# Complex rotations made of three real products, with sums and splits on GpSimd

## What was changed

A rotation is made of three real products of 256 columns: k = re (Wr + Wi), (re + im) Wi and (re - im) Wr. Then R = k - (re + im) Wi and I = k - (re - im) Wr.

- GpSimd adds Wr and Wi of each tile (1024 columns) and makes the low part of the sum; ScalarE makes the high part. GpSimd also makes the low parts of the tiles int 4 to 7 (2048 columns each), and weighs the states of the first half.
- VectorE makes re - im and re + im from the output projection and their low parts; ScalarE makes their high parts. The negations on ScalarE are gone.
- ScalarE copies k from PSUM (`keep_real`); VectorE subtracts the other bank from it into z (`combine`); ScalarE squares z from SBUF.
- VectorE's splits of the tiles int 0 to 3 and ScalarE's splits stand at other places in their programs. TensorE begins with the k of rotations 0 and 1.

```diff
+SUM_HI_KB = (209, 161, 113, 129, 165, 161, 133, 165)
+SUM_LO_KB = (215, 98, 117, 133, 215, 98, 117, 215)
...
+                def sum_weights(t):
+                    s = at("int", t)
+                    both = raw[:, s % RING, :].rearrange("p (k r d) -> p k r d", k=DK, r=2)
+                    pool.wait_ge(raw_in[s % RING], 16 * (s // RING + 1))
+                    nc.gpsimd.tensor_tensor(ws_raw[t][:, :, :], both[:, :, 0, :], both[:, :, 1, :], ALU.add).then_inc(ws_done, 1)
+
+                def split_sum(t):
+                    pool.wait_ge(ws_hi_done, t + 1)
+                    nc.gpsimd.tensor_tensor(ws_lo[t][:, :, :], ws_raw[t][:, :, :], ws_hi[t][:, :, :].bitcast(F32),
+                                            ALU.subtract).then_inc(ws_lo_done, 1)
+
+                def split(s):
+                    pool.wait_ge(hi_done, s + 1)
+                    nc.gpsimd.tensor_tensor(w_lo[:, s % RING, :], raw[:, s % RING, :], w_hi[:, s % RING, :].bitcast(F32),
+                                            ALU.subtract).then_inc(lo_done, 1)
+
+                sum_weights(0)
                 pool.wait_ge(scores_done, DK)
                 nc.gpsimd.memset(wide_t[:, :, :, :], 0.0).then_inc(wide_zeroed, 1)
 
                 nc.gpsimd.memset(ones[:, :], 1.0).then_inc(ones_set, 1)
                 nc.gpsimd.memset(spare, 1.0).then_inc(spare_set, 1)
+
+                pool.wait_ge(enc_done, 4)
+                sum_weights(1)
+                split_sum(0)
+                split_sum(1)
+
+                pool.wait_ge(o_done, DK)
+                sum_weights(2)
+                sum_weights(3)
+                split_sum(2)
+                split_sum(3)
+                pool.wait_ge(ws_used, 1)
+                sum_weights(4)
+                pool.wait_ge(ws_used, 2)
+                sum_weights(5)
+                split_sum(4)
+                split_sum(5)
+                pool.wait_ge(lo_done, at("int", 4))
+                split(at("int", 4))
+                split(at("int", 5))
+                pool.wait_ge(ws_used, 3)
+                sum_weights(6)
+                pool.wait_ge(ws_used, 5)
+                sum_weights(7)
+                split_sum(6)
+                split(at("int", 6))
+                split_sum(7)
+                split(at("int", 7))
+                for n in range(NT):
+                    pool.wait_ge(weighted, weights_done(0, n))
+                    nc.gpsimd.tensor_tensor(z[0][:, n, :, :], z[0][:, n, :, :],
+                                            weight[0][:, n, :].unsqueeze(1).broadcast_to([P, 2, HALF]),
+                                            ALU.mult).then_inc(applied[0], 1)
...
-                def split_attended(r):
+                def split_real():
                     for mt in range(DK):
-                        act.wait_ge(o_done, DK * r + mt + 1)
-                        act.activation(a_hi[:, r, :, mt, :], ps[:, 4 * r + mt, :].rearrange("p (n b) -> p n b", n=NT),
-                                       ACT.Identity, bias=o_bias[:, r, mt:mt + 1]).then_inc(a_hi_done, 1)
-
-                def negate(n):
-
-                    act.activation(neg_hi[:, n, :, :], a_hi[:, 1, n, :, :].bitcast(F32), ACT.Identity,
-                                   scale=-1.0).then_inc(neg_done, 1)
-                    act.activation(neg_lo[:, n, :, :], a_lo[:, 1, n, :, :].bitcast(F32), ACT.Identity,
-                                   scale=-1.0).then_inc(neg_done, 1)
+                        act.wait_ge(o_done, mt + 1)
+                        act.activation(plus_raw[:, :, mt, :], ps[:, mt, :].rearrange("p (n b) -> p n b", n=NT),
+                                       ACT.Identity, bias=o_bias[:, 0, mt:mt + 1]).then_inc(real_kept, 1)
+                        act.activation(a_hi[:, 0, :, mt, :], ps[:, mt, :].rearrange("p (n b) -> p n b", n=NT),
+                                       ACT.Identity, bias=o_bias[:, 0, mt:mt + 1]).then_inc(a_hi_done, 1)
+
+                def split_both(mt):
+                    act.wait_ge(both_raw, 2 * mt + 1)
+                    act.activation(a_hi[:, 1, :, mt, :], minus_raw[:, :, mt, :], ACT.Identity).then_inc(minus_hi_done, 1)
+                    act.wait_ge(both_raw, 2 * mt + 2)
+                    act.activation(plus_hi[:, :, mt, :], plus_raw[:, :, mt, :], ACT.Identity).then_inc(plus_hi_done, 1)
+
+                def split_sum(t):
+                    act.wait_ge(ws_done, t + 1)
+                    act.activation(ws_hi[t][:, :, :], ws_raw[t][:, :, :], ACT.Identity).then_inc(ws_hi_done, 1)
+
+                def keep_real(*some):
+                    for t in some:
+                        act.wait_ge(ws_used, t + 1)
+                        act.activation(unit[t // NT][:, t % NT, 0, :], ps[:, t % 4, 0:HALF], ACT.Copy).then_inc(kept, 1)
 
                 def take(t):
...
-                    act.wait_ge(ready, t + 1)
-                    both = ps[:, t % 4, :].rearrange("p (r d) -> p r d", r=2)
-                    act.activation(unit[:, c, n, :, :], both, ACT.Square).then_inc(squares, 1)
-                    act.activation(z[:, c, n, :, :], both, ACT.Copy).then_inc(free, 1)
+                    act.wait_ge(free, t + 1)
...
+                    act.activation(unit[c][:, n, :, :], z[c][:, n, :, :], ACT.Square).then_inc(squares, 1)
...
+                act.wait_ge(turned, 2 * (P // QUAD))
+                split_sum(0)
+                split_mixed(0)
+                split_mixed(1)
+                split(at("int", 3))
+                split_mixed(2)
+                split_mixed(3)
+                split_sum(1)
+                split_real()
+                split_both(0)
+                split_sum(2)
+                split_both(1)
+                split_sum(3)
                 split(at("int", 4))
+                split_both(2)
 
                 act.wait_ge(spare_set, 1)
                 act.activation(spare[:, 0:1], spare[:, 1:2], ACT.Abs_reciprocal_sqrt).then_inc(spare_set, 1)
-                split_attended(1)
-                act.wait_ge(a_lo_done, 2 * DK)
-                negate(0)
-                negate(1)
-                negate(2)
+                split_both(3)
+                keep_real(0, 1)
+                split(at("int", 5))
+                split_sum(4)
                 take(0)
...
+                def split_real():
                     for mt in range(DK):
-                        dve.wait_ge(a_hi_done, DK * r + mt + 1)
-                        dve.scalar_tensor_tensor(
-                            out=a_lo[:, r, :, mt, :], in0=ps[:, 4 * r + mt, :].rearrange("p (n b) -> p n b", n=NT),
-                            scalar=o_bias[:, r, mt:mt + 1], in1=a_hi[:, r, :, mt, :].bitcast(F32),
-                            op0=ALU.add, op1=ALU.subtract).then_inc(a_lo_done, 1)
+                        dve.wait_ge(a_hi_done, mt + 1)
+                        dve.tensor_tensor(a_lo[:, 0, :, mt, :], plus_raw[:, :, mt, :], a_hi[:, 0, :, mt, :].bitcast(F32),
+                                          ALU.subtract).then_inc(a_lo_done, 1)
+
+                def minus_and_plus(mt):
+
+
+                    re, im = plus_raw[:, :, mt, :], ps[:, 4 + mt, :].rearrange("p (n b) -> p n b", n=NT)
+                    bias = o_bias[:, 1, mt:mt + 1]
+                    dve.wait_ge(real_kept, mt + 1)
+                    dve.wait_ge(o_done, DK + mt + 1)
+                    dve.scalar_tensor_tensor(out=minus_raw[:, :, mt, :], in0=re, scalar=bias, in1=im,
+                                             op0=ALU.subtract, op1=ALU.subtract).then_inc(both_raw, 1)
+                    dve.scalar_tensor_tensor(out=re, in0=re, scalar=bias, in1=im, op0=ALU.add,
+                                             op1=ALU.add).then_inc(both_raw, 1)
+                    dve.wait_ge(minus_hi_done, mt + 1)
+                    dve.tensor_tensor(a_lo[:, 1, :, mt, :], minus_raw[:, :, mt, :], a_hi[:, 1, :, mt, :].bitcast(F32),
+                                      ALU.subtract).then_inc(minus_lo_done, 1)
+                    dve.wait_ge(plus_hi_done, mt + 1)
+                    dve.tensor_tensor(plus_lo[:, :, mt, :], plus_raw[:, :, mt, :], plus_hi[:, :, mt, :].bitcast(F32),
+                                      ALU.subtract).then_inc(plus_lo_done, 1)
+
+                def combine(t):
+
+                    c, n = divmod(t, NT)
+                    dve.wait_ge(kept, t + 1)
+                    dve.wait_ge(ready, t + 1)
+                    dve.tensor_tensor(z[c][:, n, :, :], unit[c][:, n, 0, :].unsqueeze(1).broadcast_to([P, 2, HALF]),
+                                      ps[:, 4 + t % 4, :].rearrange("p (r d) -> p r d", r=2),
+                                      ALU.subtract).then_inc(free, 1)
...
-                split_mixed(0)
-                split_mixed(1)
-                split(at("int", 0), at("int", 1))
-                split_mixed(2)
-                split_mixed(3)
-                split(at("int", 2), at("int", 3))
-                split_attended(0)
-                split(at("int", 4))
```

(168 more changed lines are left out.)

9 lines of the change are left out of this document (2 added, 7 removed).

## What the kernel has to compute

```python
R = einsum('bnd,ned->bne', attn_r, int_Wr) - einsum('bnd,ned->bne', attn_i, int_Wi)
I = einsum('bnd,ned->bne', attn_r, int_Wi) + einsum('bnd,ned->bne', attn_i, int_Wr)
phase = arctan2(Ii * Rj - Ri * Ij, Ri * Rj + Ii * Ij)      # every pair i, j of the 4 states
f = cos(phase) * strength[..., None]
sup_r = einsum('bijd,bjd->bd', f, R)
sup_i = einsum('bijd,bjd->bd', f, I)
```

## Baseline

| | before |
|---|---|
| measured, median of 3 | 419.18 us (417.39 to 432.3) |
| profiled execution, own time | 417.86 us |
| its span, slowest core (all cores 409.9 to 416.1) | 416.1 us |
| busy share of the span: TensorE, VectorE, ScalarE, GpSimd | 94%, 70%, 65%, 5% |
| rotations on TensorE, from the end of the output projection to the first transposed state | about 325.6 to 370.6 us |
| granted TensorE clock, 290 to 417 us | 1.00 |

### Its profile

One profiled execution on the slowest core, in us unless ns is written; L12 is line 12 of the kernel. 1 busy time (PEld: TensorE's weight loads), 2 busy tenths in 40 slices (PEclk: granted clock), 3 DMA queues, 4 the chain that ended last, 5 costly groups with the idle time before them and its releaser, 6 DMA issues.

```text
span 416.1 us, 5246 instructions; the slowest of 8 cores (409.9 to 416.1 us)
## 1 busy us (share of the span) xinstructions
PE 389.4 (94%) x2197; PEld 318.1 (76%) x2197; DVE 291.8 (70%) x275; ACT 271.2 (65%) x293; POOL 19.6 (5%) x23
## 2 busy tenths in 40 slices
PE   2889799899998999998999799999999999999997
PEld 1556467687786877877888688788887899999986
DVE  2487468778977789697646686557799478979330
ACT  4465555899668997777844895387596776353123
POOL 3003500000000000000000000021000000000000
PEclk9999999899998999999999999999999999999999
DMA  7999999999999999999599931053203347991000
GB/s 202 322 334 315 309 335 328 334 326 322 335 341 330 332 332 325 340 325 339 176 265 332 338 120 45 14 191 102 102 2 101 115 189 254 329 337 42 0 2 1
DMA packets 14665, 95.50 MB, mean 230 GB/s; under 512 B 1767, under 2 KB 1800, under 8 KB 3496
## 3 DMA queue, kind: packets, MB, share of 16 engines
q1 hardware_dynamic: 14354, 94.90, 69.3%
q0 software_dynamic: 288, 0.27, 0.4%
HBM read 95.09 MB, written 0.08 MB: 229 GB/s over the span
## 4 chain that ended last, share of the span: by engine, by line
PE 53%; DMA 22%; ACT 14%; DVE 8%; issue 1%; SPq 1%
DMA raw<-w_stream 22%; ACT w_hi L364 9%; PE ps L961 5%; PE ps L962 5%; PE ps L963 5%; DVE w_lo L635 5%; PE ps L1008 5%; PE ps L967 5%; PE ps L968 4%; PE ps L969 4%; PE ps L1185 3%; PE ps L983 3%; PE ps L1003 3%; PE ps L1005 3%; ACT h L389 3%; DVE m_lo L710 3%
## 5 line engine op out<-in xcount | busy, mean ns | idle before, releaser
L635 DVE TENSOR_TENSOR w_lo<-raw,w_hi 128x2048 fp32r<-128x2048 f32 x79 | 180.2, 2290 | 58.9 <-ACT w_hi L364 58.6
L364 ACT ACTIVATE w_hi<-raw 128x2048 fp32r<-128x2048 f32 x79 | 151.7, 1926 | 65.8 <-DMA raw<-w_stream 65.5
L1008 PE MATMUL ps<-w_lo,x_hi 128*128 128x512 f32 x124 | 36.1, 414 | 5.0 <-DVE w_lo L635 4.7
L1003 PE MATMUL ps<-w_hi,x_hi 128*128 128x512 f32 x124 | 35.6, 410 | 3.9 <-ACT w_hi L364 3.9
L1008 PE MATMUL ps<-w_lo,h_hi 128*128 128x512 f32 x128 | 35.4, 398 | 2.6 <-DVE w_lo L635 2.6
L1003 PE MATMUL ps<-w_hi,h_hi 128*128 128x512 f32 x128 | 35.4, 399 | 0.0
L1005 PE MATMUL ps<-w_hi,h_lo 128*128 128x512 f32 x128 | 34.7, 394 | 0.0
L1008 PEld LDWEIGHTS ps<-w_lo,x_hi 128*128 128x128 f32 x124 | 21.8, 189 | 16.2 <-DVE w_lo L635 12.7
L1005 PE MATMUL ps<-w_hi,x_lo 128*128 128x512 f32 x124 | 33.6, 393 | 0.0
L1003 PEld LDWEIGHTS ps<-w_hi,x_hi 128*128 128x128 f32 x124 | 22.8, 192 | 13.2 <-ACT w_hi L364 7.7
L1008 PEld LDWEIGHTS ps<-w_lo,h_hi 128*128 128x128 f32 x128 | 23.3, 188 | 9.5 <-DVE w_lo L635 5.0
(11 more groups left out here) (177 smaller groups left out, 611.3 us busy)
## 6 DMA issues: line engine op xcount, KB each, us to landing
raw<-w_stream SPq DMA_DIRECT2D x79, 1024.0 KB, 12.0
head_top_x<-w_stream SPq DMA_DIRECT2D x4, 1024.0 KB, 10.3
head_meas<-w_stream SPq DMA_DIRECT2D x2, 1024.0 KB, 10.1
x_raw<-xT SPq DMA_DIRECT2D x4, 256.0 KB, 11.7
raw<-w_stream SPq DMA_DIRECT2D x4, 256.0 KB, 6.8
head_x<-xT SPq DMA_DIRECT2D x1, 1024.0 KB, 7.8
head_post<-w_stream SPq DMA_DIRECT2D x1, 1024.0 KB, 13.1
head_top_z<-w_stream SPq DMA_DIRECT2D x1, 1024.0 KB, 11.7
```

The source lines that it names most:

```text
L364: act.activation(w_hi[:, s % RING, :], raw[:, s % RING, :], ACT.Identity).then_inc(hi_done, 1)
L635: dve.tensor_tensor(w_lo[:, s % RING, :], raw[:, s % RING, :], w_hi[:, s % RING, :].bitcast(F32), ALU.subtract).then_inc(lo_done, 1)
L1003: pe.matmul(ps[:, base + j, :], hi[:, k, :], wh[:, j * BANK:(j + 1) * BANK], start=k == 0, stop=False)
L1008: last = pe.matmul(ps[:, base + j, :], hi[:, k, :], wl[:, j * BANK:(j + 1) * BANK], start=False, stop=False)
```

## A guess before measuring

The prediction took TensorE, never idle, and VectorE, nearly as full, to end the rotation stage together. GpSimd's 35 us would cost VectorE 23, waits absorb some 10, the stage end 13 us later: 432 us, range 416 to 446.

## Timing with the edit

The kernel now needs 8.1% more time.

The changed kernel took 451.84 us (median of 6 runs, 449.71 to 463.16) against 418.28 us for the kernel before beside it: a ratio of 1.0811, with a 95% interval of 1.0772 to 1.0849. It is about 34 us slower. Two of the six executions of each kernel ran in a slower state, so the ratio uses the other four: 449.71 to 452.1 us after, 416.1 to 419.18 us before.

A forecast was written before the change was run, and what follows sets the result against it.

The forecast's parts named there:

- TensorE's saving of 10.7 us: Rotation stage: thirty-six matmuls of 256 columns take 4.3 us per rotation against 5.62, so eight rotations save about 10.7 us.
- VectorE gains nothing of its own: Rotation stage, VectorE's work: splits and a multiply dropped save 9.2 us, against 10.2 us added by joining products from PSUM.
- The third product starts about where it did: Start of the rotations on TensorE: standing behind two products of the real part, the third product starts about when it did.
- GpSimd's time: Rotation stage: sums, low parts, splits and multiplies on GpSimd come to about 35 us, estimated from two small additions.
- The last rotations wait for GpSimd: End of the rotation stage: the last rotations wait for GpSimd's work of about 35 us.
- Two thirds of GpSimd's time lost on VectorE: Rotation stage: VectorE loses two thirds of GpSimd's time, 23 us on 35, judged from a clamp of 0.92 against 0.43 us.
- Waits absorb some 10 us: Rotation stage: VectorE's present waits of about 7 us and shorter waits for TensorE absorb some 10 of 23 us lost.
- the prediction's own sum: Rotation stage: 23 us lost on VectorE, some 10 absorbed by waits, so the stage ends 13 us later.
- The prediction's rival: Rotation stage: engines collide seldom, GpSimd stays ahead, VectorE drops some 6 us of waits: 413 us; chances 0.10 faster, 0.17 within 2%.

## Review

### Why the prediction was right in direction and far too small

**Main cause.** GpSimd's new operations read SBUF (the on-chip memory that holds the tiles), and while one runs a VectorE operation with two inputs in SBUF stands still: the `factor` operation on 256 columns took 4.72 us beside a GpSimd split and 0.43 us alone, while the join of a rotation, with one input in PSUM, kept its 0.67 us beside the same splits. VectorE lost 39.9 us, nearly all of it in this way, and the kernel became about 34 us slower (451.84 against 418.28 us). With GpSimd's operations replaced by fills of about the same length that read nothing, all waits kept, VectorE's loss fell to 1.9 us and the kernel took 423.34 us, 1.0102 times the kernel before (0.9996 to 1.0207) where the change had made it 1.0811. So roughly seven eighths of the slowdown is this collision, and by the interval at least three quarters.

**TensorE's saving of 10.7 us: true as work, but none of it reached the end.** 256 columns went by in 0.12 us at the full clock, as was reckoned. But VectorE is nearly as full as TensorE in this stage. The three products with sums left out and GpSimd idle in the rotations took 420.74 us, ratio 1.0081 (1.0048 to 1.0115), with TensorE waiting 7.3 us for VectorE's low parts. VectorE had some 9 us more to do in that run, so what fewer columns alone would bring was not measured. The prediction said that VectorE gains nothing of its own, and that held: each operation of the stage taken at its shortest length, VectorE's work from the first rotation to the last weighted state came to 48.6 us before and 47.2 us after.

**"The third product starts about where it did": wrong.** Standing behind two products of the real part, it was to find its inputs ready. But TensorE stood 11.0 us for VectorE's low parts of re - im and re + im. GpSimd was then busy with the low parts of the third and fourth sums and with the fifth and sixth sums; just before, beside the third and fourth sums, three low parts of the real part, of 0.69 us each alone, had taken VectorE 6.0 us together. The first rotation was joined at 341.98 us, where it had been taken from PSUM at 331.27 in the kernel before; with fills in place of GpSimd's reads it was joined at 332.48. The prediction put the collisions ahead of the first rotation at nothing: it counted GpSimd's sums only from the fifth rotation on, four sums and four low parts.

**GpSimd's time: the term that was mis-sized, 35 us against 59.** The prediction reckoned 35 us for what GpSimd does in the stage; from the second sum's low part on, GpSimd ran 59 us. About 13 us of the difference are that forgotten work (the low part of the second sum, and the third and fourth sums with theirs). About 11 us come from the price of one operation, which the prediction drew as a straight line through two small additions: 1024 columns took 2.4 to 2.8 us instead of 2.0, 2048 columns 4.75 instead of 3.7, and weighting 512 columns 1.4 to 1.65 instead of 1.15 on that line.

**"The last rotations wait for GpSimd": so by the wait named, not by its cause.** TensorE stood 13.3 us for a low part from GpSimd. But GpSimd had waited 10.43 us for ScalarE ahead of it, and ScalarE, earlier in its program, 13.22 us for VectorE. With fills of about the same length on GpSimd, TensorE's longest wait for a low part was 3.7 us, and the last rotation was joined at 371.89 us instead of 404.14.

**Two thirds of GpSimd's time lost on VectorE: right here, in part by luck.** The prediction took it from one clamp that lasted 0.92 us instead of 0.43; over the stage it was 39.9 us in 63.5, or 63%. But that clamp has one input, so it was no sample of the two-input operations that lost most of the time. Nor is the share a constant: with four splits given back to VectorE it was 23.5 us in 44.4, or 53%, and beside 16 multiplications added to the kernel before about 15 us in 28.7. The Trainium skill, "SBUF — State Buffer", section "Who interferes with whom", says that a VectorE instruction with two SBUF inputs contends with a GpSimd instruction that reads SBUF but not with one that only writes it; the traces agree, 4.72 us beside a reading split and 0.42 us beside a fill.

**"Waits absorb some 10 us": wrong.** They absorbed about 2. Of 39.9 us lost on VectorE some 34 came through to the end, and about 3 of the rest had been gained ahead of the rotations, which began at 322.42 us and not at about 325.6. Between the first rotation and the last VectorE was idle for 7.2 us before (39.3 less 32.1 busy) and for 5.2 us after (62.0 less 56.8): most of its waits stayed, among them 3.5 us for ScalarE's steps on the squares, which start later when VectorE is late. With 16 multiplications that nobody needs added on GpSimd to the kernel before, VectorE lost about 15 us and the kernel 14.

With GpSimd's true 59 us, two thirds of it lost and nothing absorbed, the prediction's own sum gives 39 us and not 13, against the 34 measured.

**The strongest way to another end.** The prediction's rival was that the two engines collide seldom and VectorE drops some 6 us of waits, for 413 us. The run with fills comes nearest to that, and even it stayed at 423.34 us.

### What to carry to other kernels

Elementwise work moved from VectorE to GpSimd can cost VectorE more than it takes off, where VectorE's own operations have two inputs in SBUF: giving four splits back to VectorE added 9 us to its work, took 16 us of standstill away, and the kernel took 443.56 us instead of 449.71 to 452.1. Look in the timeline for a VectorE operation that is longer than its like and ends with a GpSimd operation, and count all of GpSimd's reading time, also ahead of the stage, against the engine that paces it. Do not count on fewer columns on TensorE where VectorE ends the same stage at the same time: three products instead of four, with sums left out and GpSimd idle, took 1.0081 times the time of the kernel before.

### What the runs showed of the hardware

- VectorE's operations with two inputs in SBUF and GpSimd's reading operations take turns by whole operations. The shorter VectorE's operation, the worse: 0.42 us became 4.72 behind a split of 2048 columns; behind multiplications of 700 columns, 1.79 us each, 0.42 us became 1.46.
- VectorE's operations with one input in SBUF and the other in PSUM were not held up: joins of 512 columns took 0.67 us beside GpSimd's splits, and the sums and differences of real and imaginary part 0.73 us beside its additions.
- Fills on GpSimd disturb VectorE's additions and multiplications little, but they can hold up its clamps, which have one input: a clamp of 768 columns took 1.39 us beside the fills and 0.69 otherwise, though one of 512 columns kept its 0.43 us beside them. Beside a reading subtraction on GpSimd a clamp of 512 columns took 2.45 us. The Trainium skill, "SBUF — State Buffer", section "Who interferes with whom", counts `tensor_scalar` among the operations whose two-port mode can contend with GpSimd; the trace agrees with that in the clamp of 768 columns, 1.39 against 0.69 us.
- TensorE slowed down after it had stood. It did nothing between 325.5 and 336.4 us; the granted clock was 0.90 in 320 to 330 us and 0.50 (1.2 GHz of 2.4) in 330 to 340 us, and the first matmuls after that, on 256 columns, started 0.21 us apart where 0.12 us is usual:

```profile
336.42 0.55 PE L1079 MATMUL ps<-w_hi,a_hi 128*128 128x256 f32 x1 [10.97 <-DVE a_lo L824]
336.77 0.42 PE L1080 MATMUL ps<-w_hi,a_lo 128*128 128x256 f32 x1
336.99 0.41 PE L1081 MATMUL ps<-w_lo,a_hi 128*128 128x256 f32 x1
337.20 0.41 PE L1079 MATMUL ps<-w_hi,a_hi 128*128 128x256 f32 x1
```

The 24 matmuls of the first rotation's second and third product so took about 5.3 us (336.42 to 341.68) instead of 2.9. From the first rotation to the last the granted clock was 0.75 on the mean, where it had been 1.00 before, and TensorE was busy for 40.4 of 62.0 us; with fills in place of GpSimd's reads it was 0.87 (332 to 372 us). What the lower clock cost by itself was not measured.
